# Half B of a top-2 expert layer is routed and its token rows are sent before half A's expert tiles; a ring of sixteen result buffers; a bias is added earlier

**Profiler page.** How to read it: one execution, slowest core, us unless ns; L and a number is a source line. 1 busy time by engine, 2 the same in 40 slices (tenths; PEclk the granted TensorE clock), 3 DMA queues, 4 the chain that set the end, 5 groups by cost and what they waited for, 6 DMA issues and landing times.

```text
span 556.8 us, 9311 instructions
## 1 busy us (share of the span) xinstructions
PE 474.3 (85%) x3138; PEld 414.1 (74%) x3138; DVE 319.2 (57%) x807; ACT 224.7 (40%) x570; POOL 232.6 (42%) x198
## 2 busy tenths in 40 slices
PE   4999999999999999988978969969976769179851
PEld 2799999975999999856867558968965536168741
DVE  5946763475456724865655883443654666157731
ACT  1750002445500014665662486246041534146641
POOL 2507775500057715423341552050471147746570
PEclk9999999999999999999986997998996999779995
DMA  8900004000000004120000000000414001143213
GB/s 307 274 16 1 1 1 143 1 1 0 1 2 1 1 22 163 46 84 1 1 1 1 2 0 1 2 1 1 176 54 113 6 24 51 51 140 95 65 32 114
DMA packets 22525, 27.78 MB, mean 50 GB/s; under 512 B 4795, under 2 KB 19137, under 8 KB 22032
## 3 DMA queue, kind: packets, MB, share of 16 engines
q1 hardware_dynamic: 18224, 22.00, 12.3%
q0 software_dynamic: 2560, 4.47, 2.4%
q10 hardware_dynamic: 1696, 0.72, 0.5%
HBM read 21.87 MB, written 9.33 MB: 56 GB/s over the span
## 4 chain that ended last, share of the span: by engine, by line
PE 64%; DVE 10%; issue 8%; ACT 7%; POOL 5%; DMA 4%; DVEq 1%; POOLq 0%; SPq 0%; ACTq 0%
PE bank L761 19%; PE bank L724 4%; PE bank L853 3%; PE bank L854 3%; PE bank L855 3%; PE bank L730 3%; PE bank L824 3%; PE bank L798 3%; POOL rows_hbm L651 2%; PE bank L708 2%; PE bank L774 2%; PE bank L749 2%; POOL y_hbm L668 2%; ACT part L1454 2%; ACT xn_tm L1344 1%
## 5 line engine op out<-in xcount | busy, mean ns | idle before, releaser
L547 POOL TENSOR_TENSOR ring<-band,pw 128x640 f32<-128x640 f32 x54 | 85.0, 1597 | 108.3 <-PE bank L761 91.1
L761 PE MATMUL bank<-ring,G 128*128 128x128 f32 x960 | 107.5, 275 | 0.0
L761 PEld LDWEIGHTS bank<-ring,G 128*128 128x128 f32 x960 | 107.4, 192 | 0.0
L668 POOL DMA_INDIRECT y_hbm<-ys,y_row x46 | 46.4, 1008 | 55.8 <-issue 35.7
L547 DVE TENSOR_TENSOR ring<-band,pw 128x640 f32<-128x640 f32 x42 | 58.5, 1426 | 12.6 <-PE bank L761 12.6
L2163 DVE TENSOR_TENSOR hb<-bank,b 128x512 f32<-128x512 f32 x46 | 31.7, 690 | 38.2 <-PE bank L855 32.7
L651 POOL DMA_INDIRECT rows_hbm<-xn_tm,slot x32 | 31.9, 997 | 32.1 <-DVE slot L2081 22.6
L1250 ACT ACTIVATE A<-bank 128x512 f32<-128x512 f32 x12 | 7.2, 597 | 92.0 <-PE bank L761 92.0
L1548 ACT ACTIVATE sil<-hb 128x256 f32<-128x256 f32 x46 | 19.2, 417 | 45.8 <-DVE hb L2163 45.6
L853 PE MATMUL bank<-W1l,gh 128*128 x46 | 24.0, 522 | 6.9 <-DVE gl L2153 5.6
L1205 PE MATMUL bank<-W,actT 128*128 x184 | 28.9, 282 | 0.4
(11 more groups left out here) (279 smaller groups left out, 1110.4 us busy)
## 6 DMA issues: line engine op xcount, KB each, us to landing
rows_hbm<-in_pad SPq DMA_DIRECT2D x2, 1518.0 KB, 9.2
rows<-rows_hbm SPq DMA_DIRECT2D x10, 264.0 KB, 4.4
W1r<-in_W SPq DMA_DIRECT2D x8, 256.0 KB, 2.8
b<-in_b SPq DMA_DIRECT2D x1, 2048.0 KB, 7.2
y_in<-y_hbm SPq DMA_DIRECT2D x8, 256.0 KB, 3.7
band<-in_band SPq DMA_DIRECT2D x4, 480.0 KB, 8.0
band<-in_band SPq DMA_DIRECT2D x1, 1920.0 KB, 7.6
W<-in_W SPq DMA_DIRECT2D x1, 1024.0 KB, 4.9
```

Source lines behind the costliest of these rows:

```text
L547: return eng.tensor_tensor(ring[:, (layer * NG + g) % RING].rearrange("p k (c w) -> p k c w", c=GC), band[:, g].unsqueeze(2).to_broadcast( ...
L668: pool.indirect_dma_start(y_hbm, bass.IndirectOffsetOnAxis(ap=y_row[:, g, n:n + 1], axis=0), ys[:, m % 4], None, bounds_check=2 * T - 1, o ...
L761: ins = pe.matmul(p[:, i * P:(i + 1) * P], G[:, g, kh * B:kh * B + P], ring[:, (layer * NG + g) % RING, kh], start=(kh == 0), stop=(kh == ...
```

**Old kernel.**

| | us |
|---|---|
| median of three runs | 562.55 |
| lowest and highest | 559.79, 564.48 |
| the profiled execution | 558.62 |
| its span on the core | 556.8 |
| TensorE busy (matmul) | 474.3 (85%) |
| VectorE busy | 319.2 (57%) |
| GpSimd busy | 232.6 (42%) |
| ScalarE busy | 224.7 (40%) |

**Reference program.**

```python
t = t + _L3_attn_ref(_ln_t(t), Wqkv, Wout, bout, proj)      # ends with "+ bout"
t = t + _L3_ffn_ref(_ln_t(t), Wg, bg, W1, b1, W2, b2)

def _L3_ffn_ref(x, Wg, bg, W1, b1, W2, b2):                  # D=128, DFF=256, E=8, K=2
    logits = jnp.einsum('bsd,de->bse', x, Wg) + bg
    topk_vals, topk_idx = jax.lax.top_k(logits, K)
    topk_w = jax.nn.softmax(topk_vals, axis=-1)
    one_hot = jax.nn.one_hot(topk_idx, n_experts, dtype=x.dtype)
    weights_per_expert = jnp.einsum('bske,bsk->bse', one_hot, topk_w)
    h = jnp.einsum('bsd,edf->bsef', x, W1) + b1
    a, g = jnp.split(h, 2, axis=-1)
    act = jax.nn.silu(a) * g
    expert_out = jnp.einsum('bsef,efd->bsed', act, W2) + b2
    return jnp.einsum('bse,bsed->bsd', weights_per_expert, expert_out)
```

**Patch.** Three things are done.

1. **Half B is routed first.** `rank(1)`, `exp_gap(1)`, `pick_first(1)`, `pick_second(1)`, `weigh(1)` and `place_slots(1)` stand ahead of tile 0; `place_tiles(1)` and `combine(1)` follow tiles 2 and 3. On GpSimd all 16 row DMAs of half B directly follow those of half A, and all 46 results come after them. Every batch of rows has a semaphore of its own, so that both halves' loads may be outstanding.
2. **Sixteen places for results** (`RING_Y = 16`) in place of four. For this `ys`, `y_in`, `fin` and `bias_rows1` change places in memory, and `lay_biases(1)` moves from behind half A's row DMAs to behind the additions of `b3o`. `BIAS_AT` goes from 12 to 8, `FINISH_AT` from 13 to 15.
3. **Bias before later low halves.** GpSimd does the low halves of segments 0 and 1, then adds `b3o` to segments 0 and 1, then does segments 2 and 3 in the same way. On VectorE `finish(3, 0)` precedes `add_projected(1)`, on ScalarE `normalise(3, 0)` precedes `key_features(10)`, and `load_tables(SILU)` comes once.

```diff
-SEND_AT = 5
-EXP_AT = 4
-RANK_AT, BIAS_AT, FINISH_AT = 6, 12, 13
+RING_Y = 16
+BIAS_AT, FINISH_AT = 8, 15
...
-            low_half(2)
-            pool.wait_ge(dma["prep"], 13 * 16)
-            for s in range(NS):
+            def add_bias(s):
+
                 wait(pool, normed(2, s))
                 xs = X_tm[:, TPS * s:TPS * s + TPS]
                 pool.tensor_tensor(xs, xs, b3o[:].unsqueeze(1).to_broadcast([P, TPS, P]), ALU.add).then_inc(biased, 1)
+
+            pool.wait_ge(dma["prep"], 13 * 16)
+            low_half(2, (0, 1))
+            add_bias(0)
+            add_bias(1)
+            low_half(2, (2, 3))
+            add_bias(2)
+            add_bias(3)
+            wait(pool, filled(("cb", 0, NS - 1)))
+            lay_biases(1, b2e)
...
-            wait(pool, filled(("qf", NJ - 1, NS - 1)))
-            lay_biases(1, b2e)
-            for m in range(SEND_AT):
-                send_y(m)
             rows_ready(1)
-            for i in range(NTH):
-                for k in range(2):
-                    send_row(1, k, i)
-                send_y(SEND_AT + i)
-            for m in range(SEND_AT + NTH, 2 * TILES):
+            for k in range(2):
+                for t in range(NTH):
+                    send_row(1, k, t)
+            for m in range(2 * TILES):
                 send_y(m)
...
+            rank(1)
             pe.wait_ge(dma["W2"], 16)
...
             key_features(9)
+            normalise(3, 0)
             key_features(10)
-            normalise(3, 0)
             turned(3, 0)
...
             std(3, 3)
+            turned(3, 3)
+            exp_gap(1)
             load_tables(SILU)
-            turned(3, 3)
...
-                if m >= 4:
-                    act.wait_ge(y_sent[m % 4], 16 * y_slot_uses(m - 4))
-                empties(act.activation(ys[:, m % 4], ps(key)[:, 0:P], ACT.Copy, scale=y_weight[:, g, n:n + 1]), key)
+                if m >= RING_Y:
+                    act.wait_ge(y_sent[m % RING_Y], 16 * y_slot_uses(m - RING_Y))
+                empties(act.activation(ys[:, m % RING_Y], ps(key)[:, 0:P], ACT.Copy, scale=y_weight[:, g, n:n + 1]), key)
...
             values3(3)
+            finish(3, 0)
             add_projected(1)
             stats(3, 1)
-            finish(3, 0)
             finish(3, 1)
...
-            dve.wait_ge(dma["b1"], 16)
             for s in (2, 3):
                 wait(dve, emptied(("lg", 1, s)))
+            pick_first(1)
+            pick_second(1)
+            gathered_low(0)
+            weigh(1)
+            place_slots(1)
+            dve.wait_ge(dma["b1"], 16)
```

More of the change, by code:

```diff
@@ L157, in psum_groups @@
     keys += [("OT3", 2), ("O3", B - 1), ("y3", 2), ("OT3", 3), ("y3", 3), ("LT", 3, 2), ("lg", 1, 2), ("LT", 3, 3), ("lg", 1, 3)]
+    keys += [("rank", 1)]
     for m in range(2 * TILES + DOWN_LAG):
@@ L165, in psum_groups @@
             keys += [("yy", m - DOWN_LAG)]
-        if m == RANK_AT:
-            keys += [("rank", 1)]
         if m == BIAS_AT:
@@ L277, in build @@
         actT = at("actT", 19520, 3, 2, P)
-        ys = at("ys", 20288, 4, P)
-        y_in = at("y_in", 20800, 2, NTH, P)
+        y_in = at("y_in", 20288, 2, NTH, P)
+        ys = at("ys", 22336, RING_Y, P)
         gh = at("gh", 24576, RING_X, TPS * P, dtype=F32R)
         gl = at("gl", 26624, RING_X, TPS * P, dtype=F32R)
-        fin = at("fin", 28688, B, HH, WW)
-        bias_rows.append(at("bias_rows1", 44304, NT, P))
+        fin = at("fin", 44304, B, HH, WW)
+        bias_rows.append(at("bias_rows1", 28688, NT, P))
         W1h = at("W1h", 33040, E8, 2 * DFF, dtype=F32R)
@@ L413, in build @@
         rows_sent = [sem(f"rows_sent{g}") for g in range(2)]
-        rows_in = [sem(f"rows_in{q}") for q in range(BATCHES)]
+        rows_in = [sem(f"rows_in{q}") for q in range(2 * BATCHES)]
         rows_indexed = sem("rows_indexed")
@@ L418, in build @@
         act_done = sem("act_done")
-        y_sent = [sem(f"y_sent{i}") for i in range(4)]
+        y_sent = [sem(f"y_sent{i}") for i in range(RING_Y)]
         y_in_sem = [sem(f"y_in{i}") for i in range(NS)]
@@ L426, in y_slot_uses @@
         def y_slot_uses(m):
-            return m // 4 + 1
+            return m // RING_Y + 1
         def normed(stage, s):
@@ L511, in load_rows @@
                     sp.dma_start(rows[g][:, first:first + n],
-                                 rows_hbm[g][P * first:P * (first + n)].rearrange("(j p) c -> p j c", p=P)).then_inc(rows_in[q], 16)
+                                 rows_hbm[g][P * first:P * (first + n)].rearrange("(j p) c -> p j c", p=P)).then_inc(rows_in[BATCHES * g + q], 16)
             def load_y(g):
@@ L518, in load_y @@
                 last = TILES * (g + 1) - 1
-                for i in range(4):
-                    sp.wait_ge(y_sent[(last - i) % 4], 16 * y_slot_uses(last - i))
+                for i in range(RING_Y):
+                    sp.wait_ge(y_sent[(last - i) % RING_Y], 16 * y_slot_uses(last - i))
                 for s in (2 * g, 2 * g + 1):
@@ L620, in _, with low_half @@
             pool.memset(V3[:, :, P:P + 1], 1.0).then_inc(ones_set, 1)
-            def low_half(stage):
-                for s in range(NS):
+            def low_half(stage, segments=range(NS)):
+                for s in segments:
                     wait(pool, emptied(("LT", stage, s)))
@@ L1168, in gather @@
                 p = bank_for(key)
-                pe.wait_ge(rows_in[q % BATCHES], 16 * (g + 1))
+                pe.wait_ge(rows_in[q], 16)
                 for i in range(tiles_of(q)):
@@ L1226, in _ @@
                     down(m - DOWN_LAG)
-                if m == RANK_AT:
-                    rank(1)
                 if m == BIAS_AT:
@@ L2177, in add_y @@
                 dve.tensor_tensor(xs, xs, y_in[:, 1, i:i + TPS], ALU.add).then_inc(y_added, 1)
-            dve.wait_ge(dma["b1"], 16)
             for s in (2, 3):
                 wait(dve, emptied(("lg", 1, s)))
+            pick_first(1)
[4 more added lines that the diff above has]
+            dve.wait_ge(dma["b1"], 16)
             for m in range(2 * TILES + 1):
                 if m < 2 * TILES:
-                    for q in gathered_at(m):
-                        if q == 0:
-                            gathered_low(q)
                     biased_hidden(m)
```

19 lines of the change are left out of this document (4 added, 15 removed).

**Estimate beforehand.** TensorE, busy 85% of the span, was taken as the bound, with a hole waiting for half B's rows. Gains of 16.4 (routing and rows) and 5.0 (bias) sum to 21.4: 562.55 - 21.4 = 541.1 us, range 536.5 to 550.

**After the run.** The edit saved 3.1% of the run time.

The changed kernel takes **543.64 us** (median of 4 runs, 542.35 to 547.21), the kernel before 561.17 (4 runs, 559.36 to 564.48): ratio **0.9691**, 95% interval 0.9623 to 0.976. Ratios and intervals are estimated from all executions of a set that were not slowed, so they are not quite the quotient of two medians. Its profiled execution took 542.35 us with a span of 540.5 (before: 558.62 and 556.8), 16.3 us less.

The account below looks back on a forecast made before the run.

Parts of the forecast that it names:

- The hole at half B's first turn: Tile 20 to 21: TensorE's wait for half B's rows goes whole, tile 21 at 476.2 instead of 492.08, 15.9 us gained.
- Loss ahead of tile 0: Last logits to tile 0: routing half B first puts tile 0's addition at 433.3, 8.0 us lost, bounds 6.3 to 9.
- Half A gets it back: Tile 0 to 20: without chores 41.3 us instead of 49.6, so early routing pays for itself within half A, to 0.3 us.
- The two rivals on half A: Half A's tiles stay slow, 546 us, chance 0.15; TensorE at 1.2 GHz through half A, 577 us, chance 0.03.
- Half B's tiles: Tile 21 to 45: 41.1 us less about 0.5 saved because TensorE no longer leaves the hole at the lower clock level.
- Results behind the rows: All 46 results queue behind rows on GpSimd from 454.5, some seven ready; ScalarE never waits, tail stays 23.6 us.
- The moved bias: Segment 0 of X, before stage 3: earlier `b3o` addition brings TensorE's turn to 373.3; 5.0 us gained, bounds 0.3 and 5.2.
- the first rival: At `shift_of`: GpSimd's long multiplication `lay_biases(1)` blocks it, gain only 16.4 + 0.3, time 545.9 us; chance 0.27.

Follow-up runs that it names:

- the last experiment: Half B's picks, ranking and slots put back between half A's tiles, rows still in one piece, on the routing part alone: 546.61 us, ratio 0.9756.
- the run with four: Four places for results instead of sixteen, on the changed kernel with `lay_biases(1)` behind half A's rows: 536.86 us, ratio 0.959.
- with pieces: Changed kernel with `lay_biases(1)` as eight instructions at its place: 538.36 us, ratio 0.9632; run again beside the unaltered one, 537.71 us, ratio 0.962.

**Why the prediction was right or wrong.**

**The hole at half B's first turn**: right in size, 15.3 us against 15.5; rows were loaded at 458.9, and 458.7 was worked out from logits at 420.05, which is nearly where they stayed. Of the two causes that the prediction named without weighing them, turns with results in GpSimd's queue and late slots, the last experiment shows that the first was enough: with the slots as late as before but the queue in one piece, the wait of 14.06 us is gone.

**Loss ahead of tile 0**: right, 8.4 against 8.0. The ranking cost 4.07 us, inside the bounds of 2.1 and 4.2 and at the upper end, since the clock was at its lower level. What I did not see is that 2.8 of the 8.4 was not needed: half A's first turns don't depend on half B's picks.

**Half A gets it back**: right, 9.4 against 8.3. Twenty steps with the chores that remain in them took 40.25 us, and 41.3 was forecast from half B's price of a step. The two rivals on half A did not come in the time, but the clock that they feared did in part: 0.67 in 430 to 440 and 0.79 in 440 to 450, both of which I had expected at the upper level. What this cost within the 40.25 was not measured apart.

**Half B's tiles**: missed by 1.4 us. I had 0.5 less than before, for the clock, and it is 0.9 more. Tiles 35 to 40, around the additions of half A's output, took 12.4 us (497.42 to 509.84) where they took 11.1 (514.64 to 525.73), so nearly all of it lies in that pause; the four additions themselves are 0.69 each in both. What makes the steps after them slower was not tried.

**Results behind the rows**: right. GpSimd begins the last result 8.85 us after tile 45's addition (526.08 and 517.23), where it was 8.86 (542.07 and 533.21), and ScalarE's waits for a place (11.2 us before) are gone. The seven results that should lie ready at 454.5 were four (445.10 to 449.38, with GpSimd's first result at 454.09). That sixteen places are more than this order needs came only from the run with four.

**The moved bias, 5.0 us: this is the step that failed.** The working up to `shift_of` at 370.4 held (370.76). What failed is "Nothing waits for it" of `lay_biases(1)`, or rather the choice between the two ends, 0.3 and 5.2, that I had for it. I saw that both instructions would start in the same moment and trusted a single row in which VectorE, starting 0.03 us after GpSimd, was not held. The trace after shows a start 0.01 us earlier that was held for 3.5 us. A tie is no margin: the chance of 0.27 for this rival was too low. The Trainium skill (SBUF — State Buffer, section "SBUF: two separate sides") has the loser of the shared port pair blocked for the other's whole instruction; the trace agrees, with 3.63 us against 0.17 where nothing stood against it, and with 0.63 where the other instruction was an eighth.

Without the hold the term is close to its size: `den` to the last logits is 4.6 us shorter than before with pieces (54.74 and 50.10), where 5.0 was forecast, and 0.9 shorter in the changed kernel.

The rest is arithmetic. Of the 5.1 us by which the profile misses the sum, 4.4 are this term; the others (+0.4, -1.1, +0.2, +1.4, -0.3) come to 0.6, and the rest is rounding. The 4.4 carries the uncertainty of the row that it comes from; by `den` it is 4.1. The rival's 545.9 is 0.9704 of the median that I started from, the forecast's 541.1 is 0.9619; measured were 0.9691, 0.9696 and 0.9691 for the changed kernel, and 0.9632 and 0.962 for the version in which the block is cut to an eighth. My forecast described that kernel. That the time itself was missed by only 2.6 us is in part luck: it was taken from a median of 562.55, and with a fourth run that median is 561.17, so by the gain it is 3.9 us. The range also holds the first rival's 545.9 and so does not tell the two apart; the measured gain of 17.5 is nearer to the rival's 16.7 than to 21.4.

**What to carry to other kernels.**

When an instruction of GpSimd that works for microseconds from SBUF is moved, its own slack is only half the question: look which short VectorE instructions on the path it can meet at the new place, whose starts shift against GpSimd's by tenths of a us from run to run, and cut it into pieces rather than hunt for a free spot. Issues in one queue that feed a later stage go ahead of those that nobody waits for yet, before anything upstream is made earlier: here that order, with places for the results it holds back (nine at one time), gave three quarters of what the routing part gained from the last logits to the last tile. And when work is put ahead of a loop, the loop's first steps that don't depend on it go first (2.8 us here).

**What the runs showed of the hardware.**

- A VectorE instruction held by GpSimd is recorded as a long instruction, not as idle time before it: 3.63 us for one of 0.13 to 0.17, 5.10 for four that take 1.11. In the list of waits it doesn't appear; the next engine's wait is put down to VectorE.
- Recorded start times don't tell who wins: `shift_of` at 370.76 lost to an instruction recorded from 370.77, while one at 334.21 was not held by one from 334.18. Four operations from 408.85 that take 1.11 us, so would have ended at 409.96, were held by one recorded only from 410.22.
- The multiplication in eight pieces took 4.60 us, in one 3.63: 0.14 us more for each further piece.
